# Decoder layer on eight cores: keys and values, B and C copies and TensorE warm-ups placed elsewhere in the front

### What is the reference?

```python
xc, res = split(x @ W_in.T + b_in)
u = silu(conv1d_causal(xc, conv_w, taps=3) + conv_b)
dlt, Bm, Cm = split(u @ W_x.T, [64, 80])
delta = softplus(dlt @ W_dt.T + b_dt)
dA, dBu = exp(delta * A), delta * Bm * u          # A = -exp(A_log)
carry = dA * carry + dBu ; y = sum_n carry * C    # within chunks of 32 steps
x1 = layernorm(x + (y * silu(res)) @ W_out.T + b_out)
k, v = ctx @ Wk.T, ctx @ Wv.T                     # used by the attention, 16 heads of 8
```

### What was edited?

Eight things are reordered or moved:

- TensorE's warm-ups before the convolution go from nine to six.
- The four warm-ups behind the second step_inputs become two, two and one, behind the semaphores of unit, base and delta of the first batch (any batch's first signal satisfies them), and write YA in place of CB.
- The keys and values are multiplied behind B and C and before the second step_inputs, into the bank CB in place of SC[1]; ScalarE copies them out before z_abs(1).
- The transposes of the second batch's du, and its residual, come later among the state inputs.
- On ScalarE silu_u(1) comes before silu_gate(0), and decays(0,1,1) and decays(0,2,0) before copy_duT(1).
- On VectorE unit and top of a batch precede the copy of B (first batch), and the copy of C comes behind the first du.
- The cast of the identity goes from VectorE to GpSimd.
- On GpSimd both diagonals come before the pieces of C.

```diff
--- before.py
+++ after.py
@@ -282,10 +282,11 @@
                 mm(xc[db][:, :, PAD:], Wconv[:, db * P:(db + 1) * P], xT, start=True, stop=True)\
                     .then_inc(S["xc_psum"], 1)
 
-            def warm_before_diagonal(n):
-
-                pe.wait_ge(S["wz_sb"], 1)
-                warm_up(n, CB)
+            def warm_before_diagonal(name, n):
+
+                pe.wait_ge(S[name], 1)
+                pe.wait_ge(S["gate_ready"], NBLK)
+                warm_up(n, YA)
 
             def warm_before_scores(n):
 
@@ -317,10 +318,10 @@
 
             def keys_values():
                 pe.wait_ge(S["context_loaded"], 16)
-                pe.wait_ge(S["delta_ready"], due("delta_ready", 1, 1))
-                mm(SC[1][:, KT_COLS], Wk, ctxT, start=True, stop=True)
+                pe.wait_ge(S["wz_sb"], 1)
+                mm(CB[:, KT_COLS], Wk, ctxT, start=True, stop=True)
                 for b in range(PB):
-                    last = mm(SC[1][:, T + b * D:T + (b + 1) * D], ctxT[:, b * L:(b + 1) * L], Wv, start=True, stop=True)
+                    last = mm(CB[:, T + b * D:T + (b + 1) * D], ctxT[:, b * L:(b + 1) * L], Wv, start=True, stop=True)
                 last.then_inc(S["kv_psum"], 1)
 
             def step_bias(b):
@@ -390,7 +391,8 @@
 
                 if (b, g) == (0, 0):
                     pe.wait_ge(S["c_split"], PIECES - 1)
-                    pe.wait_ge(S["wz_sb"], 1)
+                    pe.wait_ge(S["kT_sb"], 1)
+                    pe.wait_ge(S["v_sb"], 1)
                 else:
 
                     pe.wait_ge(S["product_done"], PRODUCTS.index((b, g, 0)))
@@ -538,7 +540,7 @@
 
 
             pe.wait_ge(S["warm_zeroed"], 1)
-            warm_up(9, M[0])
+            warm_up(6, M[0])
 
             conv_inputs(0)
             conv_inputs(1)
@@ -548,20 +550,22 @@
             step_bias(1)
             step_inputs(0)
             b_and_c()
+            keys_values()
             step_inputs(1)
-            warm_before_diagonal(4)
+            warm_before_diagonal("unit_ready", 2)
+            warm_before_diagonal("base_ready", 2)
+            warm_before_diagonal("delta_ready", 1)
             du_transposed(0)
             state_inputs(0, 0, 0)
             state_inputs(0, 0, 1)
             c_broadcast(0, 0)
-            du_transposed(1)
-            keys_values()
             state_inputs(0, 1, 0)
             residual(0)
             state_inputs(0, 1, 1)
-            residual(1)
+            du_transposed(1)
             c_broadcast(0, 1)
             state_inputs(0, 2, 0)
+            residual(1)
             state_inputs(0, 2, 1)
             state_sum(0, 0)
             c_broadcast(0, 2)
@@ -680,8 +684,8 @@
             def copy_keys_values():
                 act.wait_ge(S["kv_psum"], 1)
                 act.wait_ge(S["pool_consts"], 5)
-                fn(kT[:].rearrange("p b t -> p (b t)"), SC[1][:, KT_COLS], ACT.Copy).then_inc(S["kT_sb"], 1)
-                fn(vaug[:, :, :, 0:HD], SC[1][:, V_COLS].rearrange("p (b h e) -> p b h e", b=PB, h=H), ACT.Copy)\
+                fn(kT[:].rearrange("p b t -> p (b t)"), CB[:, KT_COLS], ACT.Copy).then_inc(S["kT_sb"], 1)
+                fn(vaug[:, :, :, 0:HD], CB[:, V_COLS].rearrange("p (b h e) -> p b h e", b=PB, h=H), ACT.Copy)\
                     .then_inc(S["v_sb"], 1)
 
             def copy_duT(b):
@@ -774,13 +778,14 @@
             conv_first_tap(1)
             copy_step_weight()
             silu_u(0)
+            silu_u(1)
             silu_gate(0)
-            silu_u(1)
             silu_gate(1)
             act.preload_act_table_set(EXP_LN)
             softplus_exp(0)
             softplus_ln(0)
             a_exponent()
+            copy_keys_values()
             z_abs(1)
             softplus_exp(1)
             softplus_ln(1)
@@ -788,10 +793,9 @@
             copy_duT(0)
             decays(0, 0, 1)
             decays(0, 1, 0)
+            decays(0, 1, 1)
+            decays(0, 2, 0)
             copy_duT(1)
-            decays(0, 1, 1)
-            copy_keys_values()
-            decays(0, 2, 0)
             decays(0, 2, 1)
             decays(0, 3, 0)
             decays(0, 3, 1)
@@ -850,6 +854,10 @@
                 gp.wait_ge(S["second_loaded"], 16)
                 gp.tensor_copy(sel_h[:], state_rows).then_inc(S["sel_ready"], 1)
 
+            def identity():
+
+                gp.tensor_copy(ident_h[:], ident).then_inc(S["ident_h_ready"], 1)
+
             def round_mask():
                 gp.wait_ge(S["third_loaded"], 16)
                 gp.tensor_copy(mask_h[:], mask).then_inc(S["mask_h_ready"], 1)
@@ -933,10 +941,11 @@
             gp.wait_ge(S["pool_consts"], 5)
 
             selector()
+            identity()
             negate_a()
             diagonal(0)
+            diagonal(1)
             c_pieces()
-            diagonal(1)
             times_u(1)
             multiplied(0, 2)
             round_mask()
@@ -995,25 +1004,27 @@
                 stt(cvc[:, db], xc[db][:, :, 0:L], conv_w[:, db, 0:1], cvb[:, db], ALU.mult, ALU.add)\
                     .then_inc(S["conv_done"], 1)
 
-            def identity():
-                ve.wait_ge(S["second_loaded"], 16)
-                ve.tensor_copy(ident_h[:], ident).then_inc(S["ident_h_ready"], 1)
-
-            def copy_b_c():
+            def copy_b():
 
                 ve.wait_ge(S["bc_psum"], 1)
                 ve.tensor_copy(B_sb[:].rearrange("p b n -> p (b n)"), DB[0][:, 0:PB * NST]).then_inc(S["b_sb"], 1)
+
+            def copy_c():
+
                 ve.tensor_copy(c_sb[:], DB[0][0:PIECES * CROWS, C_COLS]).then_inc(S["c_sb"], 1)
 
             def z_abs(b):
                 ve.wait_ge(S["z_psum"], due("z_psum", b, 1))
                 ts(flat(az[b][:]).bitcast(U32), Z[b].bitcast(U32), 0x7FFFFFFF, None, ALU.bitwise_and).then_inc(S["abs_ready"], 1)
 
-            def softplus_base(b):
+            def softplus_parts(b):
 
                 ve.wait_ge(S["e_ready"], due("e_ready", b, 1))
                 ts(UNIT[b], flat(ez[b][:]), 1.0, 1.0, ALU.add, ALU.subtract).then_inc(S["unit_ready"], 1)
                 stt(flat(top[b][:]), Z[b], 0.0, flat(ez[b][:]), ALU.max, ALU.add).then_inc(S["top_ready"], 1)
+
+            def softplus_base(b):
+
                 ve.wait_ge(S["unit_ready"], due("unit_ready", b, 1))
                 ve.wait_ge(S["top_ready"], due("top_ready", b, 1))
                 tt(flat(base[b][:]), flat(top[b][:]), UNIT[b], ALU.subtract).then_inc(S["base_ready"], 1)
@@ -1131,13 +1142,15 @@
             convolve(0)
             convolve(1)
             z_abs(0)
-            copy_b_c()
+            softplus_parts(0)
+            copy_b()
             softplus_base(0)
             step(0)
             times_u(0)
+            copy_c()
+            softplus_parts(1)
             softplus_base(1)
             step(1)
-            identity()
             scan(0, 0, 0)
             scan(0, 0, 1)
             product(0, 0, 0)
```

### What does the profiler show before the change?

One profiled execution on the slowest core, in us unless ns is written; L12 is line 12 of the kernel. 1 busy time (PEld: TensorE's weight loads), 2 busy tenths in 40 slices (PEclk: granted clock), 3 DMA queues, 4 the chain that ended last, 5 costly groups with the idle time before them and its releaser, 6 DMA issues.

```text
span 95.1 us, 1353 instructions; the slowest of 8 cores (89.8 to 95.1 us)
## 1 busy us (share of the span) xinstructions
PE 81.7 (86%) x437; PEld 55.3 (58%) x437; DVE 58.0 (61%) x122; ACT 56.2 (59%) x162; POOL 38.1 (40%) x56
## 2 busy tenths in 40 slices
PE   6999993899978577674999999999999999999900
PEld 2266970446566455553759877695978793554500
DVE  0225158679899999999983352424602166099971
ACT  6027949919999999994109239795990641380000
POOL 5000059998759875609910020000200464077040
PEclk9999999569999999998599999999999755799985
DMA  2899000000000000000000000000000000000001
GB/s 53 192 249 263 26 0 0 0 0 7 3 0 0 3 0 0 3 0 0 0 7 0 0 0 0 0 0 0 7 0 0 0 0 0 0 0 0 0 0 55
DMA packets 1240, 2.07 MB, mean 22 GB/s; under 512 B 145, under 2 KB 657, under 8 KB 1234
## 3 DMA queue, kind: packets, MB, share of 16 engines
q1 hardware_dynamic: 1234, 1.99, 8.2%
HBM read 1.86 MB, written 0.13 MB: 21 GB/s over the span
## 4 chain that ended last, share of the span: by engine, by line
PE 63%; DVE 19%; issue 9%; POOL 3%; ACT 2%; POOLq 1%; DVEq 0%
DVE state L1036 8%; PE M L486 7%; PE DB L378 6%; PE M L275 4%; PE YA L417 4%; PE DB L473 4%; PE SC L473 4%; PE SC L275 3%; DVE state L1042 2%; PE SC L282 2%; PE DB L479 2%; PE YA L427 2%; PE SC L479 2%; PE DB L386 2%; PE CB L275 1%
## 5 line engine op out<-in xcount | busy, mean ns | idle before, releaser
L1036 DVE TENSOR_TENSOR_SCAN state<-decay,DB 128x512 f32<-128x512 f32 x16 | 19.0, 1209 | 1.6 <-ACT decay L712 0.8
L712 ACT ACTIVATE decay<-delta,A_sb 128x124 f32<-128x124 f32 x64 | 19.3, 394 | 0.1
L920 POOL TENSOR_TENSOR rstd<-vareps,minus_half 128x1 f32<-128x1 f32 x6 | 3.4, 566 | 27.4 <-DVE vareps L1057 27.4
L386 PE MATMUL DB<-second,dub 128*128 128x128 f32 x48 | 8.1, 296 | 4.5 <-DVE state L1036 4.5
L895 POOL TENSOR_TENSOR state<-state 128x512 f32<-128x512 f32 x7 | 8.9, 1267 | 4.5 <-DVE state L1042 4.5
L1042 DVE TENSOR_TENSOR state<-state,CB 128x512 f32<-128x512 f32 x16 | 10.1, 672 | 0.5 <-PE CB L399 0.5
L386 PEld LDWEIGHTS DB<-second,dub 128*128 128x128 f32 x48 | 5.4, 147 | 6.4 <-DVE state L1036 6.3
L486 PEld LDWEIGHTS M<-vaug,probT 128*128 128x128 f32 x64 | 7.9, 192 | 0.9 <-issue 0.9
L901 POOL TENSOR_TENSOR kbd<-kT,second 128x512 f32<-128x512 f32 x8 | 8.2, 1041 | 0.0
L417 PE MATMUL YA<-state,second 128*128 128x256 f32 x28 | 8.1, 416 | 0.0
L914 POOL TENSOR_SCALAR decay<-decay 128x256 f32<-128x256 f32 x4 | 3.6, 888 | 10.8 <-DVE decay L1096 10.8
(11 more groups left out here) (163 smaller groups left out, 158.7 us busy)
## 6 DMA issues: line engine op xcount, KB each, us to landing
ffn<-in_ffn SPq DMA_DIRECT2D x1, 512.0 KB, 6.5
third<-in_third SPq DMA_DIRECT2D x1, 320.0 KB, 5.6
first<-in_first SPq DMA_DIRECT2D x1, 262.0 KB, 2.7
context<-in_context SPq DMA_DIRECT2D x1, 256.0 KB, 4.9
second<-in_second SPq DMA_DIRECT2D x1, 208.0 KB, 3.7
deltaw<-in_delta SPq DMA_DIRECT2D x1, 128.0 KB, 2.9
gatew<-in_gatew SPq DMA_DIRECT2D x1, 128.0 KB, 3.7
out_x<-x SPq DMA_DIRECT2D x2, 64.0 KB, 1.5
```

Of the source, the lines that this page charges most:

```text
L386: last = pe.transpose(DB[db][:, m * L:(m + 1) * L], tokens[:, m, db * P:(db + 1) * P], ident)
L712: last = fn(dst, src, ACT.Exp, scale=A_sb[:, db, g * GS + m:g * GS + m + 1])
L1036: ve.tensor_tensor_scan(flat(state[b][:, g, db]), flat(decay[b][:, g, db]), DB[db][:], 0.0, ALU.mult, ALU.add).then_inc(S["state_ready"], 1)
```

### How long did it take before?

| what | value |
|---|---|
| time, median of 3 runs | 96.87 us |
| profiled execution: its time, span of its slowest core (core 0) | 96.9 us, 95.1 us |
| spans of cores 1 to 7 | 89.8, 92.0, 92.3, 92.4, 92.6, 92.7, 92.7 us |
| core 0 busy: TensorE, VectorE, ScalarE, GpSimd | 81.7, 58.0, 56.2, 38.1 us |
| mean granted clock of cores 0, 1, 4 | 0.913, 0.966, 0.930 |
| core 0, 15.2 to 17.0 us: TensorE busy, granted clock | 0.41 us, 1.00 |
| core 0, 17.0 to 20.7 us: TensorE busy, granted clock | 3.68 us, 0.54 |
| first scan starts, core 0 / core 4 | 19.13 / 17.03 us |

### What happened to the run time?

Change in run time: +6.4%.

| | before | after |
|---|---|---|
| time, median of 4 runs (lowest to highest) | 96.83 us (96.45 to 96.90) | 102.90 us (102.83 to 103.12) |
| ratio, 95% interval | | 1.064 (1.059 to 1.069) |
| profiled execution: time, slowest core's span | 96.9 us, 95.1 us (core 0) | 102.83 us, 101.0 us (core 2) |
| core 2: TensorE busy | 78.7 us of a span of 92.0 | 87.6 us of 101.0 |

A fifth execution of the changed kernel, not in that median, took 102.71 us. In the runs further down the kernel before took 94.65 to 99.50 us from one execution to the next, so the loss of 6 us stands clear of its spread, and differences of 1 us between times do not.

What follows compares the result with a forecast made beforehand. The slowest core, core 0 at 95.1 us, was taken to bound the run; -1.7 - 0.35 - 0.1 gave a span of about 93.0. Adding 1.8 gave 94.9, with a clock-drop allowance 95.1 us, range 93.7 to 97.2.

Steps and rivals of the forecast that it cites:

- The three warm-ups less: Ahead of the convolution: it starts about 1.2 us sooner, about half coming through, 0.5 to 0.65 us, as TensorE is still slow.
- The strongest way to a slower time: 1.4 us idle drops core 0's clock, or a later drop hits another core; second step_inputs late: 97.3 us; slower 0.26.
- The gain at the end: At the end of the run: slowest core's span falls from 95.1 to about 93.0 us, likeliest time 95.1 us.
- a clock drop that returns on some core: On an unnamed core: allowance that moved the forecast time from 94.9 to 95.1 us.
- The clock at the diagonal products: Core 0's first diagonal products: full clock expected after a shorter idle stretch, 3.65 to 1.96 us, worth 1.7 us.
- The idle stretch ahead of the products: TensorE ahead of the first diagonal products: idle time shrinks from about 2 us to 1.4 us.
- Keys and values ahead of the second step_inputs: On TensorE in the front: they delay the second step_inputs by 0.88 us, twice 0.44 us.
- The late inputs of the second group: Second group's inputs: keys, values and residual(1) leave their way, saving VectorE 0.35 us.
- The sum: Core 0's whole span: -1.7 - 0.35 - 0.1 = -2.15 us, to about 93.0 us.
- about level: Spans of the cores other than core 0: +0.4 - 0.35 us, so they also carry the end at 92.7 to 93.1 us.

### Why was the prediction wrong?

**Main cause.** Taking three of the nine warm-up matmuls ahead of the convolution away made the kernel 6% slower (96.83 to 102.90 us). With that one number put back to nine, the changed kernel took 97.24 us; with that one number alone taken to six, the kernel before took 102.30. With six, TensorE stood idle for 0.25 to 1.16 us ahead of the convolution, until the first load had landed. On two of the eight profiled cores it had not reached full speed by the end of the convolution, stayed at half speed through the matmuls that followed, to about 20 us (eight matmuls of step_inputs took 2.08 us in place of 1.16), and started the first scan at 24.80 us, 7.4 us later than a core that rose in time. In the kernel before with six it was five of eight. With nine or more in a row none of 32 profiled cores was slow past 7 us. The time is that of the slowest of eight cores: 12 of 40 core spans of the changed kernel were 98 us or more, and each of its five executions had at least one of 100.9 or more.

**The step that failed: "The three warm-ups less let the convolution start about 1.2 us sooner; ... about half comes through, 0.5 to 0.65 us."** It priced the shorter warm-up as a gain and put its risk at nothing: the clock was taken to rise early in the front all the same. In the trace before all eight cores had risen by 7 us, but after nine warm-ups with hardly an idle stretch. With six the clock of some cores rose only at about 20 us, and this term became a loss of 7.4 us on them. The foretold gain is small even where the clock rises in time: core 4 started the convolution at 4.08 instead of 4.57 us, as the load allowed, and ended it 0.28 us sooner. The trace before held a warning: core 0 ran the whole convolution, two microseconds of fp32 matmuls, at half speed before it rose. The strongest way to a slower time was put at a clock drop later in the front, 97.3 us; the clock failing to rise at all was not considered. The Trainium skill, "TensorE: Matmul & The Clock Gate", Part 1, says that the slow state is the default which activity releases, and that the point of release varies with where the gate's free-running window stands at the start. The traces agree that the point varies: of two cores that started the convolution 0.01 us apart one had risen at about 5 us and one at about 20; that the window is the reason no run here shows. The same part of the Trainium skill puts the cost of the ramp under 1% of a typical span; here a late rise cost 7.4 of 101.0 us, and the measurement decides.

**The gain at the end: missed too.** The prediction let core 0's 1.7 us and 0.35 us shorten the span of the slowest core, to 93.0, and so the time to 95.1 us. With nine warm-ups and the whole reordering the kernel took 97.24 us, no less than the 96.76 of the kernel before. All its profiled cores ran the first diagonal products in 1.95 to 1.96 us, yet one spanned 95.6 us; its granted clock was 0.50 from 70 to 85 us, where an undisturbed core had 0.77. The prediction had allowed about 0.2 us for a clock drop that returns on some core; that core spanned 2.3 us more than the undisturbed one (93.3 us). Nor do the three warm-ups put back explain it: the prediction had given their absence 0.5 to 0.65 us, so by its own terms this kernel would have taken about 95.7 us (an estimate, 95.1 + 0.6). Three of its four executions took 97.14 us or more, one 95.26.

**The clock at the diagonal products: in line with the prediction, on few cases.** The prediction expected the warm-ups placed on the steps of delta to keep the clock up, worth 1.7 us on a core like core 0 of before. With nine warm-ups and the keys and values put back, three cores had core 0's late convolution (2.03 to 2.08 us) and all three ran these products in 1.95 to 1.96 us, where core 0 had taken 3.65. Over all traces 2 of 16 cores with the warm-ups in their old place took 3.60 or more, and none of 40 with the warm-ups placed on the steps of delta. These are few cases, and the placing was never varied by itself. No trace has this core with the keys and values ahead and nine warm-ups, so for the full reordering it is inferred. The idle stretch ahead of the products was foretold as 1.4 us and measured 1.44, but its length alone does not decide: one core of the kernel before with six warm-ups had a last wait of 1.30 us there and took 3.60, another had 1.42 and took 1.96.

**Keys and values ahead of the second step_inputs: right in kind and nearly in size.** From the end of the convolution to the first scan core 4 of before took 11.33 us. The changed kernel takes 11.99 on that core, and the same within 0.02 with nine warm-ups on seven of eight cores; with nine and the keys and values put back it takes 11.11 on five of eight. So the keys and values cost 0.88 us there, as their two stretches of 0.44 said, and the other moves gave 0.22 back. In absolute times core 4's first scan moved from 17.03 to 17.41 us, 0.38 later, with a convolution that ended 0.28 sooner; the prediction had +0.4 for it.

**The late inputs of the second group: right in kind.** The stretch from the first scan to the third group's shrank from 7.08 to 6.84 us on core 4, 0.24 where 0.35 was summed. From there on VectorE takes the same time in both kernels, and core 4's remaining delay of 0.13 us stays to the last group's scans (42.48 and 42.61 us).

**The sum.** For the cores other than core 0 the prediction had "about level", and core 4, which rose in time, bears it out: 92.5 us against 92.4. The end was set by the cores that did not rise.

**What stays open.** How warm-up work and idleness share the blame: with nine warm-ups that enclose 0.2 to 1.2 us of idle the kernel took 99.47 us, between both. Nor is it known what sorts the cores: with six, one that waited 0.47 us was slow, and one that waited 1.16 us ran its convolution in 1.10 us. Why the slow cores all rose only in the second step_inputs or just behind it wasn't tried. How much of the 102.9 us is due to later clock drops isn't separated either: against core 4, core 5 was 7.6 us late at the last group's scans and 6.0 at the end, core 2 7.4 and 8.5. In the kernel before with six warm-ups a core with its first scan at 23.51 us even spanned only 94.1.

### What carries over to other kernels?

Treat the warm-ups as bridging to the first real work: run them without a gap until the first load has landed on the slowest core, and judge their number by the core that rises last, over many executions. A few too many cost little: with twelve in place of nine the last core started the convolution 1.3 us later (6.11 against 4.83 us), and the time was 97.33 us (96.43 to 98.51) against 97.24 (95.26 to 97.34). Three too few cost the whole front at half speed on some cores. As the time is the slowest of eight cores, a span of 98 us or more on 12 and 14 of 40 was enough to spoil all ten executions of the two kernels with six warm-ups. When a change mixes a reordering with a smaller warm-up, time them apart: with nine warm-ups and the keys and values left where they were, the rest took 95.94 us (95.64 to 96.01) beside 96.89 (94.65 to 99.50) for the kernel before. That is no sure gain in time, but the median core span fell from 92.7 to 91.9 us.

### What was not expected of the hardware?

- Busy fp32 matmuls did not always lift the clock. On core 2 of the changed kernel TensorE was busy without a break from 4.1 to 19 us and ran at half speed all the while, though core 4 rose within its first four of the same matmuls. With six bf16 warm-ups ahead of them 7 of 16 profiled cores were slow like core 2, with nine or more in a row none of 32.
- The granted clock read 1.00 in that whole stretch. There the speed had to be read from durations: 1.13 or 2.07 us for the four matmuls of the step weight.
- The clock can also fall again in the front. In the kernel before with six warm-ups one core ran the convolution at full speed (1.10 us), then waited 1.63 us for the gate's weights; its step_inputs at 10.0 us took 1.67 us instead of 1.16, and its granted clock was 0.50 from 10.6 us on. It is one case; that the wait was the reason is not shown.
